# Zero matmuls in PE's waits and a second block with its pairs ordered by blocks

### What does this kernel compute?

```python
kv = jnp.einsum('bhil,bhjl->bijhl', k_, v_)
y = jnp.fft.irfft(kv_f * kernel_f, n=fft_size)[..., :L]
out = y + kv * D[None, None, None, :, None]
out = jnp.einsum('bijhl,bhil->bjhl', out, q_)
```

### Which lines change?

Three things change in the program.

1. `keep_clock(bank, count)` is new in PE's program: `count` matmuls of the identity with a 128x512 tile of zeros into a bank that PE is to fill next, with no semaphore on them. It is called at four kinds of places, with the bank's own wait (`fill`) moved ahead of it and the wait for the data behind it: in `probs_T` of each pair's first quarter (2), ahead of the first `x2T` tile (4), ahead of the odd `o` tiles (2, with a wait for the last head's `conv_used` ahead of it), and ahead of the first `x3T` tile (8).
2. Block 2's 36 pairs are ordered in four rows of 9. Row u holds the three products of channels 2u and 2u+1 among themselves, two products across the pairs of channels in the same half, and four with the other half. POOL forms them in 5 instructions (2 before), DVE multiplies with q in 5 (12 before), and `qx` loses its 4 extra columns, so ACT copies it in 1 (2 before).
3. PE writes the rows of 9 at a spacing of 16 columns in PSUM, so a head fills all 512 columns of its banks, 288 of them written.

```diff
+                G.tensor_tensor(rows[:, :, :, 5:9], c[:, :, 0:4].unsqueeze(3).broadcast_to((P, M, 4, 4)),
+                                c[:, :, 4:8].unsqueeze(2).broadcast_to((P, M, 4, 4)), ALU.mult)
+                G.tensor_tensor(rows[:, :, :, 0:2], two[:, :, :, 0:1].broadcast_to((P, M, 4, 2)), two, ALU.mult)
+                G.tensor_tensor(rows[:, :, :, 2], two[:, :, :, 1], two[:, :, :, 1], ALU.mult)
+                for h in range(2):
+                    ins = G.tensor_tensor(rows[:, :, 2 * h:2 * h + 2, 3:5],
...
-                for d in range(4):
...
+                V.tensor_tensor(view(pr, 4, (64, M), (8, 4), (1, 4)), view(y, 5, (64, M), (16, 4), (1, 4)),
+                                view(q, 4, (8, M), (0, 4), (1, 4)), ALU.mult)
+                V.tensor_tensor(view(pr, 36, (64, M), (8, 4), (1, 4)), view(y, 5, (64, M), (1, 4), (16, 4)),
+                                view(q, 0, (8, M), (0, 4), (1, 4)), ALU.mult)
+                V.tensor_tensor(view(pr, 0, (16, 4 * M), (8, 2), (1, 2)), view(y, 0, (16, 4 * M), (1, 2), (1, 2)),
+                                view(q, 0, (2, 4 * M), (0, 2), (1, 2)), ALU.mult)
+                V.tensor_tensor(view(pr, 2, (32, 2 * M), (8, 2), (1, 2)), view(y, 3, (32, 2 * M), (16, 2), (1, 2)),
+                                view(q, 2, (4, 2 * M), (0, 2), (1, 2)), ALU.mult)
+                V.tensor_tensor(view(pr, 18, (32, 2 * M), (8, 2), (1, 2)), view(y, 3, (32, 2 * M), (1, 2), (16, 2)),
+                                view(q, 0, (4, 2 * M), (0, 2), (1, 2)), ALU.mult).then_inc(conv_used[s], 1)
...
+            def keep_clock(bank, count):
+                for k in range(count):
+                    TE.matmul(ps[:, bank, :], ident[:], zeros[:], start=True, stop=True)
...
-                    ins = product(ps[:, 4 * (s % 2) + lt, 0:B * NPAIR],
+                    ins = product(ps[:, 4 * (s % 2) + lt, :].rearrange("p (u n) -> p u n", n=16)[:, :, 0:9],
...
             for t in range(NT):
+                bank = fill(FQ, ("x2T", t))
+                if t == 0:
+                    keep_clock(bank, 4)
                 pe.wait_ge(xl2_ready, t + 1)
-                bank = fill(FQ, ("x2T", t))
...
+                bank = fill(FC, ("o", t))
                 if k == NT // 2:
+                    pe.wait_ge(conv_used[NTR - 1], SH // NTR + 1)
+                    keep_clock(bank, 2)
                     pe.wait_ge(conv_done, SH + 2)
-                bank = fill(FC, ("o", t))
...
             for k, t in enumerate(TILES3):
+                bank = fill(FC, ("x3T", t))
+                if k == 0:
+                    keep_clock(bank, 8)
                 pe.wait_ge(x3_ready[k % NX], k // NX + 1)
-                bank = fill(FC, ("x3T", t))
```

More of the change, by code:

```diff
@@ L157, in program @@
         kvb = carve([NTR, DC * B, NPAIR], at=11904)
-        qx = carve([NTR, DC * B, 12])
+        qx = carve([NTR, DC * B, SD])
         prodb = carve([2, DC * B, 8, 8])
@@ L496, in pair_products @@
                 pool.wait_ge(conv_filled[s], i + 1)
[L497 to L502, removed]
+                c = cring[:, s, :, 0:SD]
+                two = c.rearrange("p m (u k) -> p m u k", k=2)
+                rows = kvb[:, s, :, :].rearrange("p m (u n) -> p m u n", u=4)
+                M = DC * B
+                G.tensor_tensor(rows[:, :, :, 5:9], c[:, :, 0:4].unsqueeze(3).broadcast_to((P, M, 4, 4)),
[4 more added lines that the diff above has]
+                    ins = G.tensor_tensor(rows[:, :, 2 * h:2 * h + 2, 3:5],
+                                          c[:, :, 4 * h:4 * h + 2].unsqueeze(3).broadcast_to((P, M, 2, 2)),
+                                          c[:, :, 4 * h + 2:4 * h + 4].unsqueeze(2).broadcast_to((P, M, 2, 2)),
+                                          ALU.mult)
+                ins.then_inc(kv_ready, 1)
             def half_sums(s, i):
@@ L723, in _ @@
                     act.wait_ge(conv_used[s], i + 1)
-                    A.activation(qx[:, s, :, 0:SD], qv[:, :, ds(h * SD, SD)], ACT.Copy)
-                    A.activation(qx[:, s, :, SD:12], qv[:, :, ds(h * SD, 4)], ACT.Copy).then_inc(qx_ready, 1)
+                    A.activation(qx[:, s, :, :], qv[:, :, ds(h * SD, SD)], ACT.Copy).then_inc(qx_ready, 1)
             for t in range(0, NT, 2):
@@ L1026, in head_products @@
                 dve.wait_ge(conv_done, i * NTR + s + 1)
-                y = ps[:, 4 * (s % 2):4 * (s % 2) + DC, 0:B * NPAIR].rearrange("p l (b n) -> p l b n", n=NPAIR)
-                q = qx[:, s, :, :].rearrange("p (l b) j -> p l b j", l=DC)
-                pr = prodb[:, s % 2].rearrange("p (l b) j k -> p l b j k", l=DC)
-                for d in range(4):
[L1032 to L1038, removed]
@@ L1039, in head_products @@
-                V.tensor_tensor(pr[:, :, :, 0:4, 7], y[:, :, :, 32:36], q[:, :, :, 4:8], ALU.mult)
-                V.tensor_tensor(pr[:, :, :, 4:8, 7], y[:, :, :, 32:36], q[:, :, :, 0:4], ALU.mult)\
-                 .then_inc(conv_used[s], 1)
+                y = ps[:, 4 * (s % 2):4 * (s % 2) + DC, :].rearrange("p l n -> p (l n)")
+                q = qx[:, s, :, :].rearrange("p m j -> p (m j)")
+                pr = prodb[:, s % 2].rearrange("p m j k -> p (m j k)")
+                M = DC * B
@@ new lines, in view @@
+                def view(flat, at, *dims):
+                    return bass.AP(flat.tensor, flat.offset + at, [list(flat.ap[0])] + [list(d) for d in dims])
+                V.tensor_tensor(view(pr, 4, (64, M), (8, 4), (1, 4)), view(y, 5, (64, M), (16, 4), (1, 4)),
+                                view(q, 4, (8, M), (0, 4), (1, 4)), ALU.mult)
+                V.tensor_tensor(view(pr, 36, (64, M), (8, 4), (1, 4)), view(y, 5, (64, M), (1, 4), (16, 4)),
+                                view(q, 0, (8, M), (0, 4), (1, 4)), ALU.mult)
@@ L1330, in product @@
                 return ins
+            def keep_clock(bank, count):
+                for k in range(count):
+                    TE.matmul(ps[:, bank, :], ident[:], zeros[:], start=True, stop=True)
             def probs_T(F, n, b, c, i):
                 for q in range(QB):
+                    bank = fill(F, ("pT", b, c, q), n)
+                    if q == 0 and b == c == 0:
+                        keep_clock(bank, 2)
                     pe.wait_ge(prob_ready, i * 12 + ((2 * b + c) * QB + q + 1))
-                    bank = fill(F, ("pT", b, c, q), n)
                     for g in range(4):
```

### Where does the old version spend its time?

The page is one execution under the profiler, slowest core; times in us unless marked ns, Lnnn a source line. Parts: engine busy times, 40 slices in busy tenths (PEclk is TensorE's granted clock), DMA queues, the critical chain, the costliest instruction groups (busy, mean ns, idle before and its releaser), DMA issues. The chain is left out here.

```text
span 1041.2 us, 14987 instructions
## 1 busy us (share of the span) xinstructions
PE 913.3 (88%) x4913; PEld 636.2 (61%) x4913; DVE 605.2 (58%) x1372; ACT 238.5 (23%) x748; POOL 435.7 (42%) x403
## 2 busy tenths in 40 slices
PE   4799998979799999958999989999999979997980
PEld 3566665655676666648544348677676757675840
DVE  4786869676699999995699952232232222222220
ACT  1554728272401111012210002121111111121110
POOL 1642433533366666651024033353544454534422
PEclk9989898998899999995999999999999989998995
DMA  7300000020532222103206136898898789979853
GB/s 279 104 1 1 0 0 0 0 72 1 191 103 84 76 88 79 44 1 141 102 0 262 41 114 188 241 264 261 250 268 263 225 255 291 270 197 298 257 136 54
DMA packets 44115, 143.26 MB, mean 138 GB/s; under 512 B 7280, under 2 KB 11632, under 8 KB 35120
## 3 DMA queue, kind: packets, MB, share of 16 engines
q1 hardware_dynamic: 26352, 96.46, 24.9%
q0 software_dynamic: 14912, 37.76, 18.5%
q10 hardware_dynamic: 2816, 8.59, 2.2%
HBM read 114.36 MB, written 28.43 MB: 137 GB/s over the span
## 5 line engine op out<-in xcount | busy, mean ns | idle before, releaser
L1329 PE MATMUL ps<-arena 128*128 128x128 f32 (+4 forms) x2128 | 524.9, 402 | 24.7 <-DVE arena L1040 14.6
L1329 PEld LDWEIGHTS ps<-arena 128*128 128x128 f32 x2128 | 336.5, 191 | 174.8 <-issue 123.3
L563 POOL DMA_INDIRECT out<-arena,scatter_rows x64 | 101.8, 1590 | 208.3 <-DMA out<-arena,scatter_rows 144.1
L1264 DVE TENSOR_TENSOR arena<-arena 128x256 f32<-128x256 f32 x64 | 27.3, 426 | 219.6 <-ACT arena L767 205.9
L1329 PE MATMUL ps<-features_T,arena 128*128 (+2 forms) x640 | 116.0, 338 | 0.0
L613 ACT ACTIVATE arena<-ps 128x512 f32<-128x512 f32 (+1 forms) x137 | 78.5, 590 | 137.5 <-DVE residual L1230 61.2
L1329 PEld LDWEIGHTS ps<-features_T,arena 128*128 128x128 f32 x640 | 84.7, 188 | 37.3 <-issue 37.3
L461 POOL TENSOR_TENSOR arena<-arena 128x512 f32<-128x512 f32 x48 | 49.3, 1056 | 111.8 <-DVE arena L802 111.8
L552 POOL DMA_INDIRECT arena<-token_rows,gather_rows x64 | 66.0, 1032 | 63.8 <-DVE gather_rows L1257 52.7
L623 ACT ACTIVATE arena<-arena 128x128 f32<-128x128 f32 x192 | 74.0, 389 | 45.1 <-DVE arena L790 45.0
L767 ACT ACTIVATE arena<-ps 128x256 f32<-128x256 f32 x64 | 24.5, 383 | 248.7 <-PE ps L1329 234.6
(11 more groups left out here) (172 smaller groups left out, 1088.0 us busy)
## 6 DMA issues: line engine op xcount, KB each, us to landing
arena<-wexp SPq DMA_DIRECT2D x48, 1024.0 KB
residual<-wexp SPq DMA_DIRECT2D x16, 1024.0 KB
arena<-toeplitz_rows SPq DMA_DIRECT2D x32, 256.0 KB, 3.1
arena<-ctxE SPq DMA_DIRECT2D x32, 192.0 KB, 3.2
residual<-x SPq DMA_DIRECT2D x4, 1024.0 KB, 5.4
token_rows<-arena SPq DMA_DIRECT2D x16, 256.0 KB, 2.2
arena<-suT ACTq DMA_DIRECT2D x1, 2048.0 KB, 8.1
arena<-sdT ACTq DMA_DIRECT2D x1, 2048.0 KB, 12.6
```

What stands on the lines that cost most here:

```text
L563: pool.indirect_dma_start(out, bass.IndirectOffsetOnAxis(ap=idxs[:, s % NY:s % NY + 1], axis=0), ysb[:, s % NY, :], None, compute_op=ALU.a ...
L1329: ins = TE.matmul(out_ap, lhsT, rhs, start=(n == 0), stop=(n == len(pairs) - 1))
```

### How fast was the old version?

| what | number |
|---|---|
| median of three runs | 1042.95 us |
| profiled execution | 1043.49 us |
| its span from first to last instruction | 1041.2 us |
| PE busy | 913.3 us (88%) |
| DVE busy | 605.2 us (58%) |
| POOL busy | 435.7 us (42%) |
| ACT busy | 238.5 us (23%) |
| mean granted PE clock | 0.949 of full speed |

### Did it help?

New time over old: 0.968, so faster.

The changed kernel takes 1008.1 us (median of 10 runs, 1000.7 to 1014.3) where the kernel before took 1041.1 beside it (10 runs, 1035.1 to 1045.4): ratio 0.968, 95% interval 0.965 to 0.972, or 33.0 us less. The profiled execution took 1005.1 us with a span of 1003.3 us (before 1043.5 and 1041.2); the mean granted clock of the span is 0.966 (before 0.949).

The account below looks back on a forecast made before the run. Block 2 was taken as bound by DVE, busy 24.58 of 25 us. Terms 19.2 + 1.5 + 0.6 + 8 + 0.6 = 29.9 us off 1043.5 gave 1013.6, say 1013 us; range 1004 to 1028, the forecast's own 1004 to 1019.

Parts of the forecast that it names:

- block 2: Reordered products cut a head from 5.60 to 5.0 us, PE slowest at 4.88; over 32 heads 19.2 us less.
- first `x2T`: Second norm's transposes: zeros fill PE's wait and keep full clock, 1.5 us less; bounds 0 and 2.
- `probs_T`: Block 1: zeros in PE's wait delay nothing and win 0.6 us over four places; bounds -1 and 3.
- the 768 elements of y at 1.82 ns: Block 2, DVE's second and fifth products: stepping read priced like the every-eighth-word write; bounds 1.03 and 2.6 ns.
- the 0.1 for handing over: Block 2: 0.1 us per head added to PE's 4.88 because two engines lie near each other, giving 5.0.
- Rival (c): Block 2: gaps in PSUM slow the convolution's matmuls, up to 8.8 us per head, 1135 us in all; chance 0.06.
- Rival (b): Block 2 stays at 5.2 to 5.6 us per head through DVE's stepping reads or POOL's short runs; 1026 to 1033; chance 0.17.
- Odd `o` tiles: After block 2: zeros keep full clock, so DVE waits less for the first tile; 0.6 us less, bounds 0 and 1.
- First `x3T`: Third norm's transposes and logits: eight zeros keep full clock, 8 us less; bounds 0 and 9.3, or -5 without spare time.
- rival (a): Third norm: the clock falls again in `x3T`, 8 us are lost and the time is 1021; chance 0.12.
- The 5.3 us of delay: First `x3T`: zeros run at half clock would take 14 us and delay everything behind by this much.

Follow-up runs that it names:

- e3: The changed kernel with the two inner loops of each of DVE's five products interchanged, so writes step by 8 words again: 1028.1 us, ratio 0.988.
- e4: The changed kernel with DVE's five products cut into twelve, still writing in runs: 1008.7 us, ratio 0.969 to the kernel before.
- e9: The changed kernel with zeros only ahead of the first `x2T` and first `x3T`, none in block 1 or at odd `o` tiles: 1010.0 us, ratio 0.965.
- e1: The changed kernel with every `keep_clock` call taken out, the reorder alone: 1014.8 us, ratio 0.975 to the kernel before.
- e2: The kernel before with the `keep_clock` calls and the waits around them put in, no reorder: 1035.0 us, ratio 0.994.
- e6: The changed kernel without the eight zero matmuls ahead of the first `x3T` tile: 1014.9 us, one run.
- e5: The changed kernel without the zero matmuls in `probs_T` (block 1): 1009.9 us, ratio 0.967 to the kernel before.

### Why the prediction came out as it did

The forecast was 1013 us. The change in the medians, -33.0 us, is 3.1 more than the -29.9 of its sum, and the terms differ by more than their sum does: block 2 and the first `x2T` gave 6.8 us more than forecast and `probs_T` took 3.6, so that the total came this near is in part luck.

- **Block 2: -25.1, forecast -19.2.** The mis-sized term is the 768 elements of y at 1.82 ns: the lower of the two bounds was right, with 1.04 measured. The nearest row was one of a stepping write to SBUF, and the read of PSUM isn't like it (e3). DVE's products take 2.46 us and not 2.9, POOL 4.0 and not 4.4, so the three aren't near each other, the 0.1 for handing over falls away, and the head is PE's. From the first head's first product to the last head's it is 148.50 us (276.59 to 425.09), where it was 172.27 (277.75 to 450.02), 23.8 less. The other 1.3 us, which the sum didn't have, is the end of the block: from the last head's first product to the last sum DVE takes 5.98 us (425.09 to 431.07) and took 7.25 (450.02 to 457.27). That the gain lies in the access and not in the count of instructions held (e4, and e3's five stepping products at 3.62 us a head against 3.72 for twelve).
- **Rival (c)** fell: 0.242 us per matmul with gaps in PSUM, 0.244 without. The Trainium skill (SBUF — State Buffer, Door 1: The DMA port swizzle) has any non-contiguous PSUM access slow matmuls; for fp32 matmuls into rows of 9 words at a spacing of 16 this trace shows no such cost. **Rival (b)** fell with the price of the read. The Trainium skill (Vector Engine (DVE) Microarchitecture Reference, 5.2 Measured stream behaviour on trn2) gives its rule on runs for access to SBUF. The stepping write, 1.83 ns in e3, agrees with it; taken over to the read of PSUM it doesn't fit the 1.04 measured at a step of 16 words.
- **First `x2T`: -2.4, forecast -1.5.** The clock's part is 1.84, within the bound of 2; the other 0.55, of the reorder, was not foreseen (POOL's shorter product, as argued above).
- **Odd `o` tiles: -0.75 to the first `x3T`, forecast -0.6.** Size and cause fit e9 (0.61 from the zeros), but the worth is 0.15 against e1 and 0.30 in e2, since it hangs on when the half clock would have begun. With the reorder PE's own wait there is shorter (2.68 us in e1, 5.29 before); why the clock then fell with the first tiles in e9 and a microsecond later in e1 stays open.
- **First `x3T`: -7.65, forecast -8.** It came as worked out, zeros, spare time and late fifth tile included; **rival (a)**, that the clock falls again, did not come. But the step took the 18 us at half clock of one profile as a constant, and e6 shows that beside the reorder the place is worth 3.1. The 5.3 us of delay that it names for zeros at half clock would be 5.9 by its own numbers (463.6 + 14 - 471.7); nothing rests on it.
- **`probs_T`: +3.0, forecast -0.6: the step that failed, by its sign and past its bound of one late start (1 us).** It priced the zeros by the stretch that they cover, found that stretch to be DVE's, and asked what a full clock there gives. It didn't ask where the half clock goes when the stretch stays full of waits. It came some 6 us later (from 105.8 us in e5, from 112.4 in e6), where PE is late.
- From the selection to the first gather the changed kernel takes 0.64 us more; e4, with the same order of work, does not. This was not followed.

With block 1 at its mean, -35.2 + 3.0 = -32.2 us stands against -33.0 measured.

### What carries over to other kernels?

Fill a wait of TensorE with work on zeros only where the engine that comes next on the path is TensorE, and up to the end of the wait: here a fill that left waits behind it moved the half clock further along, and what it was moved onto decided the sign. When an elementwise operation on VectorE reads PSUM and writes SBUF, lay the loops so that the write is in runs, and let the read take the steps. Before pricing a half clock by one profile, see in a second one how long it lasts.

### What did the runs show of the hardware?

- A read of PSUM in steps of 16 words cost VectorE nothing here (681 ns for 512 elements, and 681 with runs), a write to SBUF in steps of 8 words 0.8 ns more per element (1055 ns).
- With the same tiles in the same order, the granted clock stood at 0.50 for 9.6 to 19.1 us behind the first tile, and at 1.00 throughout when it was at 1.00 before it (18.2 us, PE busy 17.16). What stood just ahead of the stretch decided which of the two it began with.
- GpSimd paid nothing clear for writing short runs. Its groups in the changed kernel from 300 to 420 us, which answer to the earlier trace rows:

```profile
L515 POOL TENSOR_TENSOR arena<-arena 128x512 f32<-128x512 f32 x25 | 31.8, 1273 | 21.8 <-DVE arena L1050 21.8
L501 POOL TENSOR_TENSOR arena<-arena 128x512 f32<-128x512 f32 x24 | 26.3, 1095 | 0.0
L506 POOL TENSOR_TENSOR arena<-arena 128x128 f32<-128x128 f32 x50 | 18.9, 401 | 0.0
...
L504 POOL TENSOR_TENSOR arena<-arena 128x128 f32<-128x128 f32 x25 | 10.7, 426 | 0.0
```

The 512 products in runs of 4 (L501) take 1095 ns, less than the half sums' 1273 for as many elements, and 128 products take 426 in runs of 1 (L504), 401 in runs of 2 (L506) and 462 in the runs of 4 of the earlier trace rows.

- The experts' stage, the same code in every kernel here, took 425 to 437 us in the profiles. It is the reason why 2 or 3 us of block 1 can't be told from the whole time.
